# Dense stage in attention's tile order, part of the second tile's projection moved into attention's last slots

## Chip, cores and metric

One Trainium2 chip, one program on 8 NeuronCores. Each core computes one tile of 128 tokens of the output; the four cores of a die share one sequence and repeat the first layer for all its 512 tokens. The metric is the device time in microseconds of the slowest core, median over runs.

## What is computed

Two decoder layers with a layer norm after each residual sum. The change lies in the first two parts of layer 0 of `reference`:

```python
x = _layernorm(x + _L0_attn_ref(x, L0_attn_w_attn, L0_attn_w_proj, L0_attn_adapter_wte, L0_attn_gating), axis=-1)
x = _layernorm(x + _L0_xattn_ref(x, ctx_4096, ...), axis=-1)   # both operands rounded to 256 levels, one product
x = _layernorm(x + _L0_ffn_ref(x, ...), axis=-1)               # base weight, low-rank experts, router
```

`_L0_attn_ref` is causal attention with 32 heads over 512 tokens, plus attention to a prefix of 10 adapter rows, plus a projection by `w_proj` (1024 x 1024). For the second part the kernel needs column sums of the rounded context ("context sums"), since the zero point of the left operand is multiplied by them.

## The kernel before, in words

The kernel is written engine by engine (a block of instructions each for SP, PE, ACT, DVE and POOL, tied by semaphores); each engine goes through its instructions in the order in which they are written. Every stage ends with a barrier of all engines.

**Attention of layer 0** (`stage_attention0`). The 32 heads are 8 groups of 4 (`NG`, `G`), and the 512 tokens 4 tiles of 128 (`TT`). A unit is one head with one query tile, so 128 units; a window is the 4 units of one tile in one group. Inside a group the tiles come in the order `ORDER = (0, 3, 2, 1)`, and causality gives them 128, 512, 384 and 256 keys. All engines loop over the same slots `s` (0 to 155). In slot `s` PE makes the scores of units `s-16` and `s-15` (every even slot, `scores`), ACT the two exponentials of unit `s-17`, DVE the low part of unit `s-18` and the biased scores with their minimum (line 529), SP the DMA transpose of the probabilities of unit `s-19` (line 226), and PE multiplies the transposed probabilities of unit `s-23` by the values (`attend`). The query, key and value projection of group `lg` runs in slots `16 lg` to `16 lg + 15` (line 290). The last group's units are scored in slots 128 to 142; its tiles are finished (normalised on DVE at line 540, transposed on PE at line 406, split into `yT_h` and `yT_l`) at slots 142, 146, 150 and 154.

Odd work is put into slots by tables. `COLS_AT` places the two halves of the context sums (8 matmuls of 512 columns each, line 383): half 1 at slot 132, half 0 at slot 136. `PROJ_AT` places the output projection of tile 0, one step of 6 matmuls per 128 input rows, for 7 of the 8 steps, at slots 140 to 146 (`project_out`, lines 394 to 396). The residual input `x` (4 x 512 KB, line 259) is loaded by SP in slot 125, all four in a row, between the transposes; three quarters of its buffer held the attention weights before (`w_st`).

**Dense stage** (`stage_dense`). `SEQ` is the order of the items: proj 0, proj 1, proj 2, quant 0, proj 3, quant 1, ffn 0, and so on. Item n makes its matmuls into banks `2 (n % 2)` and the next, DVE adds the residual, layer norm follows (`Norm`), and `turn` puts the normalised rows through PE (line 875) to ACT and DVE. proj 0 makes only its last step (6 matmuls), proj 1 to 3 all 48 (line 863, `three_passes`). ACT first turns three pieces of the FFN's weight into their high parts as they arrive (line 951), then takes a logarithm for the router, then the rows of item 0. `END` and `MID` say after which item which rows are turned.

## Time and profile before

| | us |
|---|---|
| median of 3 runs | 614.76 (614.33 to 616.79) |
| profiled execution, its own time | 617.05 |
| span of its slowest core (core 7) | 615.0 |
| spans of the eight cores | 597.1 to 615.0 |

The rows further down are of core 7. Between the span and the execution's own time lie 2.05 us. PE is TensorE's matmuls, PEld its weight loads, DVE VectorE, ACT ScalarE, POOL GpSimd; SP issues most DMAs. A bracket at the end of a timeline row is the idle time of the engine just before, and what ended it. PEclk is the granted TensorE clock as a share of 2.4 GHz.

### The profile page before, as it was taken

To read this page: it belongs to the slowest core of one execution; us is meant where nothing else is said; L and a number is where in the kernel's file an instruction comes from. 1 tells how busy PE (TensorE), PEld (TensorE's weight loads), DVE (VectorE), ACT (ScalarE), POOL (GpSimd) and SP (SyncE) were. 2 spreads that over 40 slices of the span, in tenths; PEclk is the share of its full clock that TensorE was granted. 3 is DMA by queue.
4 is the path that set the end of the run, shared out by engine and by line. 5 is a ranking of instruction groups with operands and counts; after the bars stand their busy time and mean duration, and the time that the engine had idled before them with its cause. 6 is when DMAs were issued, how large, how long until landed. Compare 5 with 4: busy or idle time off the path is not lost. (4 is left out here: it accounts for less than half of the span.)

```text
span 615.0 us, 13048 instructions; the slowest of 8 cores (597.1 to 615.0 us)
## 1 busy us (share of the span) xinstructions
PE 516.4 (84%) x4748; PEld 313.0 (51%) x4748; DVE 444.3 (72%) x1106; ACT 339.5 (55%) x806; POOL 280.6 (46%) x340
## 2 busy tenths in 40 slices
PE   4668999999999999779798799989979597888652
PEld 1333656565656465534343455555856374884220
DVE  3448989898989888565358887786358496785665
ACT  4347979797878877555062322221259593756110
POOL 0446777796868672300068721213347470316200
PEclk9796999999999999978798989999989799889956
DMA  8654989999979674936172540000389912469200
GB/s 249 201 171 116 185 174 170 189 166 185 190 165 183 145 109 81 209 69 103 20 280 68 182 178 2 1 2 0 129 286 282 280 54 99 177 206 223 51 1 34
DMA packets 101552, 86.29 MB, mean 140 GB/s; under 512 B 90096, under 2 KB 91504, under 8 KB 99952
## 3 DMA queue, kind: packets, MB, share of 16 engines
q1 hardware_dynamic: 99024, 72.60, 48.5%
q0 software_dynamic: 2464, 12.85, 8.5%
q8 instruction: 38, 0.62, 0.5%
q14 instruction: 26, 0.21, 0.1%
HBM read 66.29 MB, written 0.52 MB: 109 GB/s over the span
## 5 line engine op out<-in xcount | busy, mean ns | idle before, releaser
L290 PE MATMUL bank<-a_w_h,xT 128*128 128x384 f16 x512 | 150.2, 338 | 15.4 <-DVE a_w_l L70 7.8
L488 ACT ACTIVATE a_probs<-bank,a_nmax 128x128 f16<-128x128 f32 (+3 forms) x128 | 68.6, 536 | 35.7 <-DVE a_nmax L529 30.1
L290 PE MATMUL bank<-a_w_l,xT 128*128 128x384 f16 x256 | 86.6, 338 | 0.0
L290 PEld LDWEIGHTS bank<-a_w_h,xT 128*128 128x128 f16 x512 | 51.1, 100 | 50.5 <-issue 10.5
L529 DVE CUSTOM_DVE_ANT_0 bank<-bank,a_bias 128x128 f32<-128x128 f32 (+3 forms) x128 | 60.4, 510 | 22.0 <-PE bank L333 18.7
L489 ACT ACTIVATE bank<-bank,a_nmax 128x128 f32<-128x128 f32 (+3 forms) x128 | 65.4, 511 | 0.0
L70 DVE SCALAR_TENSOR_TENSOR a_probs<-bank,a_probs 128x128 f16<-128x128 f32 (+3 forms) x128 | 61.1, 481 | 4.2 <-ACT bank L489 3.8
L674 POOL TENSOR_TENSOR a_t<-a_qk,a_cos 128x256 f32<-128x256 f32 x32 | 25.9, 808 | 71.6 <-ACT a_qk L452 52.1
L265 PE MATMUL bank<-a_v_h,a_probsT 128*128 128x32 f16 x320 | 38.0, 180 | 8.4 <-DMA a_probsT<-a_probs 4.4
L265 PEld LDWEIGHTS bank<-a_v_h,a_probsT 128*128 128x128 f16 x320 | 27.3, 97 | 30.0 <-issue 16.3
L656 POOL TENSOR_TENSOR a_w_l<-x,a_w_h 128x768 f16<-128x768 f32 x24 | 39.4, 1642 | 2.0
L863 PE MATMUL bank<-de_w_h,xT 128*128 128x512 f16 x128 | 39.4, 379 | 0.0
L266 PE MATMUL bank<-a_v_l,a_probsT 128*128 128x32 f16 x320 | 36.9, 177 | 0.0
L267 PE MATMUL bank<-a_v_h,a_probsT 128*128 128x32 f16 x320 | 36.9, 177 | 0.0
L759 POOL TENSOR_TENSOR de_rstd<-de_ve,de_half 128x1 f32<-128x1 f32 x12 | 6.6, 550 | 64.0 <-DVE de_ve L740 64.0
L863 PE MATMUL bank<-s,yT_h 128*128 128x512 f16 x100 | 31.6, 399 | 3.4 <-PEq L65 2.3
L678 POOL TENSOR_TENSOR a_t<-a_qk,a_sin 128x128 f32<-128x128 f32 x64 | 33.5, 543 | 0.0
L290 PEld LDWEIGHTS bank<-a_w_l,xT 128*128 128x128 f16 x256 | 25.6, 100 | 10.3 <-issue 2.0
L446 ACT ACTIVATE a_w_h<-x 128x768 f16<-128x768 f32 x32 | 27.1, 846 | 6.1 <-DMA x<-in_w_attn 6.0
L70 DVE SCALAR_TENSOR_TENSOR l_pT_l<-bank,l_pT_h 128x512 f16<-128x512 f32 x32 | 22.1, 689 | 11.4 <-ACT l_pT_h L1504 11.1
L1362 PE MATMUL bank<-ident,l_probs 128*128 128x128 f32 x128 | 21.5, 294 | 7.9 <-issue 6.5
L489 ACT ACTIVATION_READ_ACCUMULATOR bank<-bank,a_nmax 128x1 f32 x128 | 28.1, 220 | 0.0
(315 smaller groups left out, 1500.7 us busy)
## 6 DMA issues: line engine op xcount, KB each, us to landing
x<-in_w_attn POOLq DMA_DIRECT2D x24, 384.0 KB, 4.9
de_p_st<-in_w_base SPq DMA_DIRECT2D x8, 512.0 KB, 3.9
s<-in_w_q SPq DMA_DIRECT2D x1, 4096.0 KB, 15.6
l_s<-in_w_xq SPq DMA_DIRECT2D x4, 1024.0 KB, 10.1
l_s<-in_w_o SPq DMA_DIRECT2D x1, 4096.0 KB, 16.3
s<-in_w_xk SPq DMA_DIRECT2D x1, 4096.0 KB, 30.0
l_s<-in_ctxT SPq DMA_DIRECT2D x1, 4096.0 KB, 13.7
x<-in_w_attn SPq DMA_DIRECT2D x8, 384.0 KB, 8.6
```

Source lines behind the costliest of these rows:

```text
L70: return eng.scalar_tensor_tensor(out=out, in0=src, scalar=scale, in1=hi, op0=ALU.mult, op1=ALU.subtract)
L265: pe.matmul(out, lh, rh, start=start, stop=False)
L266: pe.matmul(out, lh, rl, start=False, stop=False)
L267: return pe.matmul(out, ll, rh, start=False, stop=stop)
L290: mm = pe.matmul(LIN[i % 2][:, 0:QKV], m.xT[:, i, k, int(p == 2), :], (w_l if p == 1 else w_h)[:, lg % 2, k, :], start=(n == 0), stop=(n = ...
L446: act.activation(w_h[:, lg % 2, at, :], w_st[:, at, :], ACT.Copy, scale=WS).then_inc(w_hi, 1)
L488: act.activation(probs[:, u % RING, 0:n], SC[u % 4][:, 0:n], ACT.Exp, bias=shift, scale=-1.0).then_inc(exp_hi, 1)
L489: act.activation(SC[u % 4][:, 0:n], SC[u % 4][:, 0:n], ACT.Exp, bias=shift, scale=-1.0, accum_out=tot[:, w % (2 * TT), 0, u % G:u % G + 1] ...
L529: dve.tensor_tensor_reduce(SC[u % 4][:, 0:n], SC[u % 4][:, 0:n], bias[:, T - n:T], -1.0, BIG, ALU.add, ALU.min, nmax[:, u % RING:u % RING ...
L656: pool.tensor_tensor(w_l[:, lg % 2, at, :], w_st[:, at, :], w_h[:, lg % 2, at, :], ALU.subtract).then_inc(w_lo, 1)
L678: pool.tensor_tensor(o2[:, :, :, z * h:(z + 1) * h], src[:, :, :, (1 - z) * h:(2 - z) * h], sn, ALU.mult).then_inc(rope_part, 1)
L863: mm = pe.matmul(bank(n, h)[:, :], lhs(k, int(z == 2)), (rhs_l if z == 1 else rhs_h)[:, k, halves(h)], start=(i == 0), stop=(last and i == ...
```

## The change

Attention's tile order becomes the dense stage's: item t of each kind now works on tile `ORDER[t]`, so that the second item is tile 3 and the last tile 1. `m.x[:, t]` holds the rows of tile `ORDER[t]`.

- The projection of tile 0 is spread over slots 137, 139, 141, 143, 145, 146 and 147. Seven of the eight steps of tile 3 follow in slots 148 to 154, into banks 2 and 3, which held scores.
- In the dense stage, proj 1 makes only its last step, as proj 0 does.
- The context sums' half 0 moves from slot 136 to slot 128, ahead of the prefix scores that use the same bank; the order of the halves is turned.
- The four loads of `x` move from slot 125 to slots 112, 116, 120 and 124, one in each. The first goes to the quarter that never held weights and waits for nothing.

```diff
+ORDER = (0, 3, 2, 1)
...
-        COLS_AT = {NG * ROUND + 8: 0, NG * ROUND + 4: 1}
-        PROJ_AT = {NG * ROUND + 12 + k: k for k in range(KT - 1)}
+        COLS_AT = {NG * ROUND: 0, NG * ROUND + 4: 1}
+        PROJ_AT = {NG * ROUND + at: (0, k) for k, at in enumerate((9, 11, 13, 15, 17, 18, 19))} | \
+            {NG * ROUND + 20 + k: (1, k) for k in range(KT - 1)}
+        X_AT = {(NG - 1) * ROUND + G * n: (TT - 1, 0, 1, 2)[n] for n in range(TT)}
...
-                    if s == ROUND * NG - 3:
-                        sp.wait_ge(w_lo, 4 * (NG - 2))
-                        for t in range(TT):
-                            sp.dma_start(m.x[:, t, :], d["x"][t * P:(t + 1) * P, :]).then_inc(x_in, 16)
+                    if s in X_AT:
+                        n = X_AT[s]
+                        if n < TT - 1:
+                            sp.wait_ge(w_lo, 4 * (NG - 2))
+                        sp.dma_start(m.x[:, n, :], d["x"][ORDER[n] * P:(ORDER[n] + 1) * P, :]).then_inc(x_in, 16)
...
                         pe.wait_ge(v_lo, TT * (g + 1) + 1)
+                    else:
+                        pe.wait_ge(col_done, 1)
                     pe.wait_ge(z_step, g + 1)
...
                     if h:
                         pe.wait_ge(qkt_lo, 2 * NG)
+                    else:
                         pe.wait_ge(ones_done, 1)
                         pe.wait_ge(p_done, 2 * KT)
-                    else:
-                        pe.wait_ge(at_lo, NG)
+                        pe.wait_ge(z_sum, NG)
...
-                def project_out(k):
-                    if k == 0:
+                def project_out(n, k):
+                    if n == 0 and k == 0:
                         pe.wait_ge(col_done, 2)
+                        pe.wait_ge(at_lo, NG)
                         pe.wait_ge(p_done, 2 * PIECES)
-                    pe.wait_ge(yt_lo, TT * k + ORDER.index(0) + 1)
+                    if n == 1 and k == 0:
+                        pe.wait_ge(exp_lo, UNITS - 2)
+                    pe.wait_ge(yt_lo, TT * k + n + 1)
+                    at = slice(ORDER[n] * P, (ORDER[n] + 1) * P)
                     for h in range(2):
                         cols = slice(h * HALF, (h + 1) * HALF)
...
+                        out = m.ps[2 * n + h][:, :]
+                        pe.matmul(out, m.yT_h[:, k, at], m.s1h[:, k, cols], start=(k == 0), stop=False)
...
+        tile = lambda t: slice(ORDER[t] * P, (ORDER[t] + 1) * P)
...
-                            three_passes(n, h, lambda k, low: (m.yT_l if low else m.yT_h)[:, k, at], m.s1h, m.s1l, True,
-                                         0 if n else KT - 1).then_inc(mm_ready, 1)
+                            three_passes(n, h, lambda k, low: (m.yT_l if low else m.yT_h)[:, k, tile(t)], m.s1h, m.s1l, True,
+                                         0 if n > 1 else KT - 1).then_inc(mm_ready, 1)
```

The rest of the diff puts `tile(t)` or `ORDER[t]` where the tile's own number stood (the core's selection of its tile, keys and values of layer 1), and renames a local table from `ORDER` to `PIECE_AT`.

## Rows read from the trace of the kernel before

**Rows 1.** Timeline of PE: start us, us, operation, count, [idle before <-releaser]
```profile
256.36 0.23 PE L333 MATMUL bank<-a_qkT_h 32*128 32x128 f16 x2 [0.30 <-DVE a_probs L70]
...
260.54 0.21 PE L265 MATMUL bank<-a_v_h,a_probsT 128*128 128x32 f16 x1 [3.84 <-DMA a_probsT<-a_probs]
...
263.57 0.61 PE L333 MATMUL bank<-a_qkT_h 32*128 32x512 f16 x2 [0.77 <-DVE a_qkT_l L70]
...
265.93 3.36 PE L383 MATMUL bank<-qb,ones 128*128 128x512 bf16 x8
...
269.78 0.39 PE L333 MATMUL bank<-a_qkT_h 32*128 32x512 f16 x2
```

**Rows 2.** Stretch 260 to 265 us: busy us of PE, PEld, DVE, ACT, POOL; PEclk, DMA share, GB/s
```profile
260.00:265.00 5.00, 3.11 (x26) 1.53 (x27) 2.07 (x7) 2.54 (x10) 0.00 (x0) 0.50 1.14 124
```

**Rows 3.** DMA issues, 249.5 to 262 us: count, KB each, median us to landing
```profile
x<-in_x SPq DMA_DIRECT2D x4, 512.0 KB, 6.4
a_probsT<-a_probs SPq DMA_TRANSPOSE x7, 5.5
```

**Rows 4.** The transposes of line 226, 90 to 215 us: who waited, and time to landing
```profile
  ACT a_probs L488: 1.0, 1
...
DMA to landing us min/median/max: 2.3/4.0/8.0
```

**Rows 5.** Timeline of PE, last slots of attention and start of the dense stage
```profile
275.74 3.58 PE L383 MATMUL bank<-qb,ones 128*128 128x512 bf16 x8
...
279.31 0.33 PE L333 MATMUL bank<-a_qkT_h 32*128 32x384 f16 x2
...
282.00 0.28 PE L333 MATMUL bank<-a_qkT_h 32*128 32x256 f16 x2
...
287.74 0.28 PE L333 MATMUL bank<-a_qkT_h 32*128 32x256 f16 x2
...
291.29 0.18 PE L265 MATMUL bank<-a_v_h,a_probsT 128*128 128x32 f16 x1
...
292.04 0.38 PE L394 MATMUL bank<-s,yT_h 128*128 128x512 f16 x1
...
293.34 0.18 PE L265 MATMUL bank<-a_v_h,a_probsT 128*128 128x32 f16 x1
...
294.86 0.18 PE L265 MATMUL bank<-a_v_h,a_probsT 128*128 128x32 f16 x1
...
301.66 0.59 PE L863 MATMUL bank<-s,yT_h 128*128 128x512 f16 x1 [2.32 <-PEq L65]
```

**Rows 6.** Timeline of DVE, last slots of attention
```profile
280.19 0.57 DVE L529 CUSTOM_DVE_ANT_0 bank<-bank,a_bias 128x384 f32<-128x384 f32 x1 [1.82 <-PE bank L333]
...
288.45 0.43 DVE L529 CUSTOM_DVE_ANT_0 bank<-bank,a_bias 128x256 f32<-128x256 f32 x1 [3.27 <-PE bank L333]
...
299.68 0.29 DVE L70 SCALAR_TENSOR_TENSOR yT_l<-bank,yT_h 128x128 f16<-128x128 f32 x1 [0.73 <-ACT yT_h L505]
```

**Rows 7.** Timeline of ACT, start of the dense stage
```profile
311.15 1.06 ACT L951 ACTIVATE de_w_h<-de_p_st 128x1024 f16<-128x1024 f32 x1 [11.50 <-DMA de_p_st<-in_w_base]
...
314.76 1.28 ACT L981 ACT_TABLE_LOAD   x1
...
317.12 1.43 ACT L965 ACTIVATE de_affine<-bank,q_zp,q_inv 128x512 f32<-128x512 f32 x2
```

**Rows 8.** Timeline of DVE, start of the dense stage
```profile
307.47 0.81 DVE L748 TENSOR_SCALAR de_rows<-de_sums,de_mv,de_rstd 128x1024 f32<-128x1024 f32 x1 [0.74 <-POOL de_rstd L759]
...
323.73 1.27 DVE L1105 SCALAR_TENSOR_TENSOR de_sums<-bank,x 128x512 f32<-128x512 f32 x2
```

**Rows 9.** Timeline of PE, transposes and second layer's matmuls of the dense stage
```profile
315.66 1.04 PE L875 MATMUL bank<-ident,de_rows 128*128 128x128 f32 x8
...
328.88 1.09 PE L875 MATMUL bank<-ident,de_rows 128*128 128x128 f32 x8 [1.82 <-DVE de_rows L748]
...
330.01 5.30 PE L906 MATMUL bank<-qb,de_qaT 128*128 128x512 bf16 x16
```

More of the change, by code:

```diff
@@ L88, in stage_attention0 @@
         SLOTS = START + UNITS + 3 * G
-        ORDER = (0, 3, 2, 1)
         EXP, LOW, TURN, ATTEND = 1, 2, 3, 7
@@ L385, in context_sums @@
                     mm.then_inc(col_ready, 1)
[L387 to L388 removed]
+                def project_out(n, k):
+                    if n == 0 and k == 0:
                         pe.wait_ge(col_done, 2)
+                        pe.wait_ge(at_lo, NG)
                         pe.wait_ge(p_done, 2 * PIECES)
[L391 removed]
+                    if n == 1 and k == 0:
+                        pe.wait_ge(exp_lo, UNITS - 2)
+                    pe.wait_ge(yt_lo, TT * k + n + 1)
+                    at = slice(ORDER[n] * P, (ORDER[n] + 1) * P)
                     for h in range(2):
                         cols = slice(h * HALF, (h + 1) * HALF)
[L394 to L396 removed]
+                        out = m.ps[2 * n + h][:, :]
+                        pe.matmul(out, m.yT_h[:, k, at], m.s1h[:, k, cols], start=(k == 0), stop=False)
+                        pe.matmul(out, m.yT_h[:, k, at], m.s1l[:, k, cols], start=False, stop=False)
+                        pe.matmul(out, m.yT_l[:, k, at], m.s1h[:, k, cols], start=False, stop=False)
                 def prefix_attend(w):
@@ L429, in _ @@
                     if s in PROJ_AT:
-                        project_out(PROJ_AT[s])
+                        project_out(*PROJ_AT[s])
                     if (g := attending(s, PS_AT)) is not None:
@@ L819, in stage_dense @@
         FREE_FROM = -(-2 * (KT * EX + C) // C)
-        ORDER = (*range(FREE_FROM, KT), *range(FREE_FROM))
+        PIECE_AT = (*range(FREE_FROM, KT), *range(FREE_FROM))
         HI_AT = {0: range(0, 3), 2: range(3, 6), 4: range(6, 8)}
@@ L935, in turn_values @@
                     pe.wait_ge(kvt_done, t + 1)
-                    pe.transpose(VALUES[:, t * P:(t + 1) * P], m.kvT[:, t * P:(t + 1) * P], m.ident[:, :])
+                    pe.transpose(VALUES[:, tile(t)], m.kvT[:, tile(t)], m.ident[:, :])
                 pe.wait_ge(kv_in, 16)
@@ L950, in piece @@
                     act.wait_ge(p_in[n % STAGING], 16 * (n // STAGING + 1))
-                    act.activation(w_h[:, ORDER[n], :], p_st[:, n % STAGING, :], ACT.Copy, scale=WS).then_inc(p_hi, 1)
+                    act.activation(w_h[:, PIECE_AT[n], :], p_st[:, n % STAGING, :], ACT.Copy, scale=WS).then_inc(p_hi, 1)
                 def rows_turned(n):
@@ L956, in rows_turned @@
                     if layer == "ffn":
-                        act.activation(m.x[:, t, :], ln.rows[:, n % 2, :], ACT.Copy, scale=sel[:, t:t + 1]).then_inc(saved, 1)
+                        act.activation(m.x[:, t, :], ln.rows[:, n % 2, :], ACT.Copy, scale=sel[:, ORDER[t]:ORDER[t] + 1]).then_inc(saved, 1)
                     else:
@@ L975, in keys_values @@
                     act.wait_ge(kvt_ready, t + 1)
-                    act.activation(m.kvT[:, t * P:(t + 1) * P], KV[t % 2][:, 0:P], ACT.Copy).then_inc(kvt_done, 1)
+                    act.activation(m.kvT[:, tile(t)], KV[t % 2][:, 0:P], ACT.Copy).then_inc(kvt_done, 1)
                 for n, (layer, t) in enumerate(SEQ):
@@ L1059, in rows_turned @@
                             if t == 0:
-                                dve.tensor_scalar(own, new, sel[:, 0:1], None, ALU.mult).then_inc(own_turned, 1)
+                                dve.tensor_scalar(own, new, sel[:, ORDER[0]:ORDER[0] + 1], None, ALU.mult).then_inc(own_turned, 1)
                             else:
-                                dve.scalar_tensor_tensor(out=own, in0=new, scalar=sel[:, t:t + 1], in1=own,
+                                dve.scalar_tensor_tensor(out=own, in0=new, scalar=sel[:, ORDER[t]:ORDER[t] + 1], in1=own,
                                                          op0=ALU.mult, op1=ALU.add).then_inc(own_turned, 1)
@@ L1340, in three_passes @@
                     return mm
-                pe.transpose(SC[1][:, (TT - 1) * P:], m.kvT[:, (TT - 1) * P:], m.ident[:, :]).then_inc(v_turned, 1)
+                last = slice(ORDER[TT - 1] * P, (ORDER[TT - 1] + 1) * P)
+                pe.transpose(SC[1][:, last], m.kvT[:, last], m.ident[:, :]).then_inc(v_turned, 1)
                 for g in range(NG):
```

9 lines of the change are left out of this document (3 added, 6 removed).

## Prediction, before any run of the changed kernel

> **What bounds the kernel now.** I read the timelines of PE and DVE from slot 128 of attention (254 us) to the start of the dense stage, then the timelines of ACT, DVE and PE behind it. Every other stage issues the same instructions before and after, so the change is worth what it moves between these two points.
>
> Until slot 128 PE is filled by the projections of queries, keys and values. From there it waits. At 256.70 it has made the scores of slot 130 and stands for 3.84 us, until a transpose of probabilities lands [rows 1]. Those transposes queue behind the four loads of `x` on SP: in this stretch they take 5.5 us in the middle to land [rows 3]. In the stretch 90 to 215 us, where pieces of 512 KB also pass between the transposes but one at a time, they take 4.0 us and one wait of 1.0 us is all that comes of it [rows 4]. Behind the stall TensorE is granted 0.50, the 1.2 GHz level [rows 2], and half 1 of the context sums takes 3.36 us for 8 matmuls. At the 2.4 GHz level a matmul of 512 columns takes 0.217 us (one projection step of 6 is 1.30 us, 292.04 to 293.34) [rows 5], so 8 should take 1.74.
>
> Later the last slots are held up by what PE does between the scores. Half 0 of the sums takes 3.58 us at 275.74 [rows 5], and DVE then waits 1.82 us for scores; two projection steps lie between the scores of slots 140 and 142, and DVE waits 3.27 us [rows 6]. From 287.74 on PE runs without a gap worth naming, and the stage ends with DVE's last low part at 299.97 [rows 6]. The dense stage's first matmul follows at 301.66 [rows 5], 1.69 us later: the barrier.
>
> **The change, part by part.** I follow the start of the scores of each even slot, and call the last, of slot 142, the turning point: before it PE waits for others, behind it PE's own work sets the end.
>
> *Slots 112 to 127.* Four loads, four slots apart, take the place of one piece of work on SP's queue. The nearest rows are those of 90 to 215 us [rows 4]: nothing to 1.0 us. I take 0, because PE is full there and a transpose has four slots before it is needed. The weights that three of them wait for are long converted by then.
>
> *Slot 130.* Half 0 of the sums now stands ahead of it: 1.74 us, less the 0.30 us for which PE waited anyway [rows 1]: 256.36 becomes 257.8, +1.4. DVE, ACT and SP queue behind these scores.
>
> *Slot 132.* From the end of the stall (260.54) to these scores (263.57) it took 3.03 us: transpose of the keys, ACT, DVE, PE [rows 1]. The same chain now starts behind the scores of slot 130, at 258.1, and gives 261.1: **-2.5**. PE idles some 1.7 us in it, so the clock may fall here too.
>
> *Slot 134.* Half 1 of the sums stays ahead of it: 3.36 us at the low level or 1.74. Between 0 and -1.6, I take the middle, -0.8: **-3.3** in all.
>
> *Slot 138.* Half 0 of the sums leaves (3.58 us) and a projection step comes (1.3 us, or 2.7 at half the clock). PE gains 0.9 to 2.3, but DVE waited only 1.82 for these scores [rows 6], which is the most that can count. I take -1.4: **-4.7**.
>
> *Slot 140.* A step comes ahead of it that was not there: 0 to +1.3. DVE did not wait for these scores before, so part is hidden; I take +0.5: **-4.2**.
>
> *Slot 142.* One step instead of two since slot 140. The step that left cost between 1.3 and 2.7; DVE's 3.27 us of waiting [rows 6] bounds it. Since PE took 5.74 us from 282.00 to 287.74 [rows 5], more than the rest explains at the full level, I take the upper end, -2.6: **-6.8**. The turning point moves from 287.74 to 280.9.
>
> *Behind the turning point.* PE still has: 11 projection steps (4 of tile 0, 7 of tile 3) at 1.30 us, 14.3; 9 attends at 0.22 (293.34 to 294.86 is 1.52, with a step in it), 2.0; prefix and transpose of two windows at 0.53 (291.29 to 292.04 is 0.75, with an attend in it), 1.1 [rows 5]; scores and the last transpose, some 0.7. That is 18.1 us without a wait. One remains: the first attend of a window needs the low part of an earlier one, which DVE makes only behind the new scores; 0 to 1.4, taken as 1.0. So 19.1 us: 280.9 + 19.1 = 300.0. DVE's tail, which ended the stage before, is hidden under the last three steps. With the barrier of 1.69 the dense stage starts at 301.7 instead of 301.66: **0.0**. The loads and sums moved give 6.8 us, and the 42 matmuls of tile 3 (9.1 us) eat it.
>
> *Dense stage.* PE is rid of the same 42 matmuls, 9.1 us. They don't lie on the path. ACT waits 11.50 us for the first weight piece, converts three, loads a table at 314.76, and reaches the rows of item 0 at 317.12 [rows 7], 15.5 us behind the stage's start whatever PE does; PE had turned these rows at 315.66 [rows 9]. DVE comes to proj 1's sums at 323.73 [rows 8], 8 us after PE made them, because it stands behind those rows. So proj 1's layer norm ends as before, and PE, which waited 1.82 us for it [rows 9], now waits some 9. Gain 0; upper bound of a gain in the rivals.
>
> A longer gap has a price of its own to weigh. Behind the wait of 1.82 us the 8 transposes took 1.09 us, near the 1.04 of 315.66, but the 16 matmuls of quant 0 took 5.30 [rows 9], where 16 at 0.217 would be 3.5: the clock fell behind the gap, not at once. With the longer gap all 24 can run at the low level, at most 1.0 + 1.9 = 2.9 us more. I take 0, as PE is there the engine that waits for DVE; 2.9 is kept for the range. The Trainium skill, TensorE: Matmul & The Clock Gate, section on the clock gate, says that "the default state is throttled, and activity releases the throttle". By that sentence the emptied proj 1 costs the whole 2.9 us if PE's end counted, 617.7 us; by the rows 614.8.
>
> *Sum.* Against the profiled execution (617.05 us, its span 615.0 and 2.05 around it): 0.0 + 0.0 gives 617.05, 0.4% above the median of the runs. Against the median: **614.8 us**.
>
> **Rivals.**
> 1. *TensorE stays at 2.4 GHz in the last slots and the waits shrink.* All favourable ends: -2.9 (the chain of slot 132 without half-rate parts), -1.6, -1.8, 0, -3.3: the turning point 9.6 us earlier, at 278.1, no wait behind it: dense stage at 298.0, 3.7 us sooner, **611.1**. For it: the projection steps are spread and fill gaps. Against it: an idle stretch remains before slot 132 and one before slot 136, and gaps like these were followed by 0.50 [rows 2].
> 2. *The dense stage did wait for PE.* Rows 0 were normalised at 308.28 [rows 8] and turned at 315.66 [rows 9], so the turn can come 7.4 us sooner. If that carries through, **607.4**. Against it: ACT's order [rows 7].
> 3. *Slower: the steps run at 1.2 GHz between the scores.* Place: slots 137, 139 and 141, ahead of the scores that DVE and ACT live on. Unfavourable ends: -2.5, 0, -0.9, +1.3, -1.3: turning point only 3.4 us earlier. It decides from the point where less than 6.8 us is won before slot 142. Then the dense stage starts at 305.1, 3.4 us later, and with one more step at half rate behind it (1.4) **618.2 to 619.6**. For it: the clock fell twice in these slots before, at both halves of the sums.
> 4. *The loads of x still collide*: DMA stalls come back in slots 112 to 128. The 3.84 us stay, the rest as forecast: **618.6**. Against it: rows 4.
>
> **How the numbers follow.** A measurement of this kernel tells 0.5%, 3.1 us, from no change. Forecast 0.52, all of it within 3.1 us; rival 1 0.20 and rival 2 0.07, faster; rival 3 0.16 and rival 4 0.05, slower. Faster 0.27, same 0.52, slower 0.21. The forecast's own range is 612.5 to 617.5. The whole range, 610.0 to 618.6, takes in rival 1, the forecast, rival 4 and the near part of rival 3, and leaves out rival 2 and half of rival 3, 0.15.
>
> **What would show it.** Right: no wait of PE for a transpose near slot 130; scores of slot 142 near 281 us; projection steps back to back from there to some 300 us, PE the last engine at the barrier; the first weight piece on ACT 9.5 us behind the start of the dense stage as before, and PE waiting 8 us or more before the second turn there. Wrong: the dense stage shorter by several us between its first matmul and its first FFN item (rival 2); scores of slot 142 at 278 or at 284 (rivals 1 and 3); transposes that land later than 5 us in slots 112 to 128 (rival 4).

## The result, and the profile after

The changed kernel takes 619.11 us (median of 20 runs), the kernel before 615.56 us beside it; the ratio of the runs is 1.006, 95% interval 1.0033 to 1.0087, so it is slower by about 3.7 us. (The comparisons leave disturbed runs out; where an experiment had too few others it has no ratio, and where a profile was disturbed only the cores of the other die, or stretches ahead of the disturbance, are read.)

Core 7 was read ahead of the run, and is read here again. All times of a core are set against the scores of slot 128, the last slot with projections of queries, keys and values beside it. PE, core 7, last slots of attention and first matmul of the dense stage, after the change (start us, us, operation, count, [idle before <-releaser]):

```profile
255.35 0.23 PE L336 MATMUL bank<-a_qkT_h 32*128 32x128 f16 x2
...
256.38 1.89 PE L388 MATMUL bank<-qb,ones 128*128 128x512 bf16 x8
258.42 0.23 PE L336 MATMUL bank<-a_qkT_h 32*128 32x128 f16 x2
...
261.62 0.39 PE L336 MATMUL bank<-a_qkT_h 32*128 32x512 f16 x2 [1.51 <-DVE a_qkT_l L71]
...
263.06 3.25 PE L388 MATMUL bank<-qb,ones 128*128 128x512 bf16 x8
...
267.00 0.39 PE L336 MATMUL bank<-a_qkT_h 32*128 32x512 f16 x2
...
273.34 0.59 PE L404 MATMUL bank<-s,yT_h 128*128 128x512 f16 x1
...
276.00 0.50 PE L336 MATMUL bank<-a_qkT_h 32*128 32x384 f16 x2
...
278.69 0.19 PE L268 MATMUL bank<-a_v_h,a_probsT 128*128 128x32 f16 x1 [1.38 <-DVE yT_l L71]
...
279.01 0.38 PE L404 MATMUL bank<-s,yT_h 128*128 128x512 f16 x1
...
280.39 0.28 PE L336 MATMUL bank<-a_qkT_h 32*128 32x256 f16 x2
...
283.35 0.28 PE L336 MATMUL bank<-a_qkT_h 32*128 32x256 f16 x2
...
303.88 0.59 PE L874 MATMUL bank<-s,yT_h 128*128 128x512 f16 x2 [1.67 <-PEq L66]
```

The wait of 3.84 us for a transpose [rows 1] is gone; the transposes of this stretch land in 3.2 us in the middle, 5.5 before [rows 3]:

```profile
a_probsT<-a_probs SPq DMA_TRANSPOSE x9, 3.2
```

The scores of slot 142 come at 283.35, 28.0 us behind those of slot 128 (33.1 before), and the dense stage 20.5 us behind them (13.9 before). So the dense stage starts 48.5 us behind slot 128, and 47.0 before. It then takes longer, too. The same steps in the trace of all eight cores, from the scores of slot 128, slot 142, the start of the dense stage (D) and the first transpose of layer 1 (mean of eight cores, us; in brackets the cores of a pair 0/1, 2/3, 4/5, 6/7 that reach the dense stage first, and second, each by its own time from its first instruction):

| | before | after | difference |
|---|---|---|---|
| start of slot 128 | 253.0 | 253.2 | +0.2 |
| slot 128 to slot 142 | 33.8 | 28.7 | -5.2 |
| slot 142 to D | 13.9 | 20.6 | +6.6 |
| D to layer 1 | 135.3 (134.7 / 136.0) | 137.0 (134.4 / 139.5) | +1.6 (-0.2 / +3.5) |
| layer 1 to the end | 168.2 | 168.9 | +0.7 |
| span, mean of the cores | 604.3 | 608.2 | +3.9 |

These are one profiled execution of each kernel, and their +3.9 is what the runs show. Two terms make most of it: attention +1.5 and dense stage +1.6, and the dense stage's part falls on the cores that come second, the late ones. The +0.7 of layer 1, where no instruction differs, is left unexplained.

What happens in the dense stage is seen where DVE quantises rows 1. (A turn is the 8 transposes of one item's rows, counted from the first item; affine 0 is ACT's first operation behind the first turn.) The timeline of DVE before the change, core 7:

```profile
330.61 0.48 DVE L1068 TENSOR_SCALAR de_clip<-de_affine 128x512 f32<-128x512 f32 x1 [1.79 <-ACT de_affine L965]
331.13 1.15 DVE L1070 TENSOR_SCALAR de_qaT<-de_clip 128x512 bf16<-128x512 f32 x1
332.19 2.33 DVE L1068 TENSOR_SCALAR de_clip<-de_affine 128x512 f32<-128x512 f32 x1
334.56 1.15 DVE L1070 TENSOR_SCALAR de_qaT<-de_clip 128x512 bf16<-128x512 f32 x1
```

The timeline of POOL beside it, same kernel and core:

```profile
328.36 2.45 POOL L1130 TENSOR_TENSOR de_bT_l<-de_w_l,de_bT_h 128x1024 f16<-128x1024 f32 x1
330.78 1.22 POOL L1127 TENSOR_SCALAR de_p_st<-de_p_st 128x1024 f32<-128x1024 f32 x1
332.08 2.17 POOL L1130 TENSOR_TENSOR de_w_l<-de_p_st,de_w_h 128x1024 f16<-128x1024 f32 x1
334.22 1.21 POOL L1127 TENSOR_SCALAR de_p_st<-de_p_st 128x1024 f32<-128x1024 f32 x1
```

The timeline of PE after the change, core 7, second turn and the matmuls behind it:

```profile
332.95 1.97 PE L886 MATMUL bank<-ident,de_rows 128*128 128x128 f32 x8 [12.20 <-DVE de_rows L758]
...
334.98 5.35 PE L917 MATMUL bank<-qb,de_qaT 128*128 128x512 bf16 x16
```

The timeline of DVE after, core 7, with the router's last constant ahead of it:

```profile
318.69 1.88 DVE L1060 TENSOR_TENSOR de_lp<-de_msk,de_prior 128x16 f32<-128x16 f32 x1 [4.91 <-ACT de_prior L992]
...
334.92 1.26 DVE L1079 TENSOR_SCALAR de_clip<-de_affine 128x512 f32<-128x512 f32 x1 [2.02 <-ACT de_affine L976]
336.22 2.22 DVE L1081 TENSOR_SCALAR de_qaT<-de_clip 128x512 bf16<-128x512 f32 x1
338.36 1.26 DVE L1079 TENSOR_SCALAR de_clip<-de_affine 128x512 f32<-128x512 f32 x1
339.65 2.22 DVE L1081 TENSOR_SCALAR de_qaT<-de_clip 128x512 bf16<-128x512 f32 x1
```

The timeline of POOL after, core 7:

```profile
318.41 2.13 POOL L1141 TENSOR_TENSOR de_w_l<-de_p_st,de_w_h 128x1024 f16<-128x1024 f32 x1
...
332.44 2.45 POOL L1141 TENSOR_TENSOR de_bT_l<-de_w_l,de_bT_h 128x1024 f16<-128x1024 f32 x1
334.85 1.04 POOL L1138 TENSOR_SCALAR de_p_st<-de_p_st 128x1024 f32<-128x1024 f32 x1
335.98 2.17 POOL L1141 TENSOR_TENSOR de_w_l<-de_p_st,de_w_h 128x1024 f16<-128x1024 f32 x1
338.12 1.21 POOL L1138 TENSOR_SCALAR de_p_st<-de_p_st 128x1024 f32<-128x1024 f32 x1
339.42 2.17 POOL L1141 TENSOR_TENSOR de_w_l<-de_p_st,de_w_h 128x1024 f16<-128x1024 f32 x1
```

Read the two engines side by side. Each of these DVE operations, from SBUF to SBUF, ends 0.3 us behind the end of the POOL operation beside it, so DVE advances by one operation for each of POOL's. Before, the first clip started at 330.61, 0.20 us ahead of the end of POOL's work on `bT` (330.81): it lost little (0.48 us), and the other three paid for a short, a long and a short one of POOL's. After, the second turn runs at 1.2 GHz (granted clock 0.50) behind a wait of 12.20 us: 1.97 us against 1.09 [rows 9]. From the turn's start the clip comes 0.24 us later, at 334.92, 0.03 us behind the end of the same POOL work (334.89), and now all four pay a whole operation, short, long, short, long. From the turn's start to the end of the last rounding it is 8.92 us instead of 6.83, 2.1 us more.

That POOL stands in the same place both times is the program's order: it starts its work on `bT` right behind the root of these rows (`de_rstd`, POOL's part of their layer norm), and DVE's rows, and so the turn, wait for the same root. From the start of the root (326.70 before, 330.78 after) to the end of that work it is 4.11 us in both kernels. From the second turn to the fourth it takes 24.8 to 24.9 us on every core after. Before, it takes 22.8 on the four late cores, and 24.3 on the four first ones, where PE turned these rows later behind the root and DVE paid the four whole operations already.

On ACT, the other clock of this stage, core 7 again (answers to [rows 7]):

```profile
312.92 1.06 ACT L962 ACTIVATE de_w_h<-de_p_st 128x1024 f16<-128x1024 f32 x1 [14.27 <-DMA de_p_st<-in_w_base]
...
317.07 1.28 ACT L992 ACT_TABLE_LOAD   x1
...
319.44 1.43 ACT L976 ACTIVATE de_affine<-bank,q_zp,q_inv 128x512 f32<-128x512 f32 x2
```

The affine comes 15.6 us behind D, 15.5 before: bound by the weights' loads on this core. On the cores that come first the first piece lands 6.1 to 6.5 us behind D instead of 8.7 to 10.6, in both kernels; there the affine waited for the turn before (14.6 to 14.7 us behind D) and does not after (12.3, on one core 12.9).

### The profile page after: what moved, and what is told of

Its sections match the earlier page's. It is cut to its first block and busy times, and to the rows that moved or that the text cites. A ratio compares the mean times of both kernels' runs of the same rounds, so it can differ in the third digit from the quotient of the medians.

```text
span 617.0 us, 13051 instructions; the slowest of 8 cores (600.6 to 617.0 us)
## 1 busy us (share of the span) xinstructions
PE 511.8 (83%) x4748; PEld 309.4 (50%) x4748; DVE 448.6 (73%) x1106; ACT 339.6 (55%) x806; POOL 281.6 (46%) x340
## 5 line engine op out<-in xcount | busy, mean ns | idle before, releaser
L293 PE MATMUL bank<-a_w_h,xT 128*128 128x384 f16 x512 | 147.8, 333 | 13.1 <-DVE a_w_l L71 10.2
L498 ACT ACTIVATE a_probs<-bank,a_nmax 128x128 f16<-128x128 f32 (+3 forms) x128 | 68.5, 535 | 36.2 <-DVE a_nmax L539 32.6
L293 PE MATMUL bank<-a_w_l,xT 128*128 128x384 f16 x256 | 85.1, 332 | 0.0
L539 DVE CUSTOM_DVE_ANT_0 bank<-bank,a_bias 128x128 f32<-128x128 f32 (+3 forms) x128 | 60.3, 510 | 24.9 <-PE bank L336 21.6
L293 PEld LDWEIGHTS bank<-a_w_h,xT 128*128 128x128 f16 x512 | 50.3, 98 | 47.5 <-DVE a_w_l L71 12.3
L688 POOL TENSOR_TENSOR a_t<-a_qk,a_sin 128x128 f32<-128x128 f32 x64 | 33.8, 547 | 0.0
L886 PE MATMUL bank<-ident,de_rows 128*128 128x128 f32 x96 | 13.7, 287 | 19.4 <-DVE de_rows L758 15.5
L1791 POOL TENSOR_SCALAR l_bias<-rel,slopes 128x512 f32<-128x512 f32 x32 | 22.3, 706 | 15.2 <-DVE l_nmax L1606 14.8
L1606 DVE CUSTOM_DVE_ANT_0 l_probs<-bank,l_bias 128x512 f32<-128x512 f32 x32 | 21.7, 682 | 9.1 <-issue 4.8
## 6 DMA issues: line engine op xcount, KB each, us to landing
s<-in_w_q SPq DMA_DIRECT2D x1, 4096.0 KB, 14.7
```

Of the source, the lines that this page charges most:

```text
L293: mm = pe.matmul(LIN[i % 2][:, 0:QKV], m.xT[:, i, k, int(p == 2), :], (w_l if p == 1 else w_h)[:, lg % 2, k, :], start=(n == 0), stop=(n = ...
L498: act.activation(probs[:, u % RING, 0:n], SC[u % 4][:, 0:n], ACT.Exp, bias=shift, scale=-1.0).then_inc(exp_hi, 1)
L539: dve.tensor_tensor_reduce(SC[u % 4][:, 0:n], SC[u % 4][:, 0:n], bias[:, T - n:T], -1.0, BIG, ALU.add, ALU.min, nmax[:, u % RING:u % RING ...
L688: pool.tensor_tensor(o2[:, :, :, z * h:(z + 1) * h], src[:, :, :, (1 - z) * h:(2 - z) * h], sn, ALU.mult).then_inc(rope_part, 1)
```

## The experiments

The theory: attention pays for the second tile's matmuls nearly in full, and the dense stage does not give them back, because DVE, not PE, sets its pace, and DVE waits for POOL. The rivals: the stage waits for PE's clock itself; the loads of `x` or the steps between the scores are what was mis-sized. The table gives, for each kernel, means of cores: slot 128 to slot 142, slot 142 to D (range), D to layer 1 on the cores first and second in their pair, and the ratio to before with its interval.

| kernel | 128-142 | 142-D | D to layer 1 | ratio |
|---|---|---|---|---|
| before | 33.8 | 13.9 | 134.7 / 136.0 | 1 |
| after | 28.7 | 20.5 to 20.9 | 134.4 / 139.5 | 1.006 (1.003 to 1.009) |
| first tile only | 29.0 | 13.7 to 14.0 | 135.5 / 138.0 | none |
| busy gap | 27.9 | 20.5 to 20.9 | 133.4 / 138.5 | 1.003 (0.996 to 1.010) |
| x together | 32.6 | 20.5 to 20.9 | 134.7 / 138.4 | 1.013 (1.003 to 1.023) |
| x alone | 29.9 | 13.9 to 14.0 | 134.6 / 135.5 | none |
| POOL small | 28.7 | 20.5 to 20.9 | 126.8 / 129.2 | one run |
| step moved | 28.4 | 20.8 to 21.1 | 133.8 / 136.8 | one run |
| turn early | 28.9 | 13.7 to 14.0 | 134.8 / 135.3 | 0.996 (0.992 to 1.000) |
| half second | 29.2 | 17.3 to 17.7 | 136.4 / 138.3 | 0.998 (0.994 to 1.001) |
| PSUM clip | 29.1 | 20.5 to 20.9 | 129.4 / 133.3 | 1.012 (0.992 to 1.032) |
| best | 29.0 | 13.7 to 14.0 | 130.4 / 133.4 | 0.981 (0.968 to 0.994) |
| before, PSUM clip | 33.4 | 13.9 to 14.0 | 132.2 / 133.0 | 0.987 (0.971 to 1.002) |
| half, PSUM clip | 29.3 | 17.3 to 17.7 | 130.8 / 133.1 | 0.990 (0.981 to 0.999) |

**First tile only.** After, less the second tile's steps.

```diff
-        PROJ_AT = {NG * ROUND + at: (0, k) for k, at in enumerate((9, 11, 13, 15, 17, 18, 19))} | \
-            {NG * ROUND + 20 + k: (1, k) for k in range(KT - 1)}
+        PROJ_AT = {NG * ROUND + at: (0, k) for k, at in enumerate((9, 11, 13, 15, 17, 18, 19))}
...
-                                         0 if n > 1 else KT - 1).then_inc(mm_ready, 1)
+                                         0 if n else KT - 1).then_inc(mm_ready, 1)
```

> After, without the second tile's projection in attention; the dense stage makes it whole, as before. Theory: the 42 matmuls cost attention nearly all the time they take, and what is behind the turning point (scores of slot 142) is again DVE's tail, 13.9 us to the dense stage as before and not 20.5 as after; the scores of slot 142 stay 28 us behind those of slot 128 on most cores. In the dense stage PE has work until shortly before the second turn, so from the second turn (rows 1) to the fourth (rows 3) it takes 22.8 us on the cores that start the stage second in their pair, not 24.8. Together 6.6 us from attention and 2 to 4 from the dense stage on the slow cores: 609 to 611 us, 0.987 to 0.992 of before. Rival: the dense stage is longer for another reason than PE's idle gap (then second to fourth turn stays at 24.8 on all cores, and the time is 612 to 613 us). Rival: the 42 matmuls lay beside waiting in attention (then the dense stage starts less than 3 us sooner, and the time is over 615 us).

In attention as expected: 13.7 to 14.0 us behind slot 142, so the 42 matmuls (9.1 us of work) cost attention 6.8. In the dense stage only in part: 22.8 us from the second to the fourth turn on the three cores, of the four read, where PE's gap ahead of it was 1.84 to 2.25 us, 24.9 on the one where it was 4.28. The time was not resolved.

**Busy gap.** After, with 24 matmuls whose result nobody reads in PE's gap.

```diff
+                    if n == 2:
+                        pe.wait_ge(t_lo, 1)
+                        for i in range(24):
+                            pe.matmul(EXT[:, :], m.yT_h[:, i % KT, 0:P], m.s1h[:, i % KT, 0:HALF], start=True, stop=True)
                     if n in END:
                         turn(END[n])
```

> After, with 24 matmuls more in the dense stage, whose result nobody reads, between proj 2 and the second turn, started when the first half of rows 0 is quantised, about 8.6 us ahead of that turn. Theory: after the long gap the turn's 8 transposes run at 1.2 GHz (1.97 us against 1.09), DVE's first clip of rows 1 comes 0.24 us later, and misses the free moment between two of POOL's operations; from there DVE's four operations of both halves fall one of POOL's operations later each, which costs 2.1 us. With PE busy ahead of the turn it takes 1.0 to 1.1 us, and from the second to the fourth turn it is 22.8 us, not 24.8, on most cores: 617 us, about 2 us less than after. Rival: the clock has nothing to do with it, the turn is short and the distance stays 24.8 (619 us, as after). Rival: the matmuls themselves run at the low level and end too late: the turn begins up to 1.8 us later (620 to 621 us).

The timeline of PE, core 7:

```profile
326.94 6.96 PE L930 MATMUL bank<-s,yT_h 128*128 128x512 f16 x24 [4.12 <-DVE de_qaT L1085]
335.75 1.09 PE L886 MATMUL bank<-ident,de_rows 128*128 128x128 f32 x8 [1.85 <-DVE de_rows L758]
```

The timeline of DVE, core 7, on rows 1:

```profile
337.49 0.48 DVE L1083 TENSOR_SCALAR de_clip<-de_affine 128x512 f32<-128x512 f32 x1 [1.79 <-ACT de_affine L980]
338.00 1.15 DVE L1085 TENSOR_SCALAR de_qaT<-de_clip 128x512 bf16<-128x512 f32 x1
339.07 2.33 DVE L1083 TENSOR_SCALAR de_clip<-de_affine 128x512 f32<-128x512 f32 x1
341.44 1.15 DVE L1085 TENSOR_SCALAR de_qaT<-de_clip 128x512 bf16<-128x512 f32 x1
```

The turn takes 1.09 us again, the clip slips in again, and the distance from the second to the fourth turn is 22.8 us on seven cores; on the eighth the turn still took 1.90 us, and the distance is 24.9. So work that is thrown away shortens this distance by 2.1 us. From D to layer 1 the stage is only 1.0 us shorter, as part is given back ahead of the second turn and behind the fourth. The time does not resolve it (1.003, interval 0.996 to 1.010).

**x together.** After, with the four loads of `x` in slot 125 as before.

```diff
-        X_AT = {(NG - 1) * ROUND + G * n: (TT - 1, 0, 1, 2)[n] for n in range(TT)}
+        X_AT = {NG * ROUND - 3: range(TT)}
...
-                        n = X_AT[s]
-                        if n < TT - 1:
-                            sp.wait_ge(w_lo, 4 * (NG - 2))
-                        sp.dma_start(m.x[:, n, :], d["x"][ORDER[n] * P:(ORDER[n] + 1) * P, :]).then_inc(x_in, 16)
+                        sp.wait_ge(w_lo, 4 * (NG - 2))
+                        for n in X_AT[s]:
+                            sp.dma_start(m.x[:, n, :], d["x"][ORDER[n] * P:(ORDER[n] + 1) * P, :]).then_inc(x_in, 16)
```

> After, with the four loads of x again together in slot 125, as before. Theory: the loads hold up the transposes of probabilities, PE waits 3 to 6 us for one near slot 130 again, and the clock falls behind it: scores of slot 142 at 32 to 34 us behind slot 128, not 28; 623 to 624 us, 1.012 to 1.015 of before. Rival: with half 0 of the sums ahead of slot 130 PE is busy while the transpose comes, so the stall shrinks to 1 to 2 us: 620 to 621 us.

PE waits 1.7 to 4.6 us for a transpose on every core again (three of them a second time, 1.2), and slot 142 comes 32.6 us behind slot 128, not 28.7: the loads are worth 3.9 us. The first stalls lie between the two expectations, on three cores at the rival's 1 to 2 us; the time does not tell the two apart.

**x alone.** Before, with the loads of `x` spread.

```diff
+        X_AT = {(NG - 1) * ROUND + G * n: (TT - 1, 0, 1, 2)[n] for n in range(TT)}
...
-                    if s == ROUND * NG - 3:
-                        sp.wait_ge(w_lo, 4 * (NG - 2))
-                        for t in range(TT):
-                            sp.dma_start(m.x[:, t, :], d["x"][t * P:(t + 1) * P, :]).then_inc(x_in, 16)
+                    if s in X_AT:
...
```

> Before, with the four loads of x in slots 112, 116, 120 and 124, the quarter without weights first, and nothing else changed. Theory: the stall at slot 130 goes (3.8 us, 6.4 on two cores) and what follows keeps its length, 13.9 us from slot 142 to the dense stage and 135 us for the dense stage; scores of slot 142 at 29 to 30.5 us behind slot 128, not 33; 611 to 612 us, 0.993 to 0.995 of before. Rival: a transpose of keys or the sums stand in the way at once (then slot 132 still comes 8 us behind slot 128, and the time is 615 us). Rival: the sooner loads hold up earlier slots: scores of slot 128 come over 1 us later than in before.

As expected in the trace: no wait for a transpose, 29.9 us to slot 142 (33.8 before), 13.9 from there. Of the 5.2 us that the change wins ahead of slot 142, then, 3.9 are the loads' alone. The start of slot 128 is where it was on seven cores (248.4 to 255.5) and at 262.4 on one, so that the last rival is not excluded for that core. One core shows the dense stage's loss without the matmuls moved: PE waited 3.45 us ahead of the second turn, the turn took 1.97 us, and from there to the fourth it was 24.9 us. The time was not resolved.

**POOL small.**

```diff
                     pool.wait_ge(p_hi, n + 1)
-                    scaled_lo(w_l[:, PIECE_AT[n], :], p_st[:, n % STAGING, :], w_h[:, PIECE_AT[n], :], p_done)
+                    if n < 3:
+                        at = slice(0, 8)
+                        scaled_lo(w_l[:, PIECE_AT[n], at], p_st[:, n % STAGING, at], w_h[:, PIECE_AT[n], at], p_done)
+                    else:
+                        pool.wait_ge(x_lo, 2)
+                        pool.memset(w_l[:, PIECE_AT[n], :], 0.0).then_inc(p_done, 1)
...
                 ln.pool_setup(pool)
+                for n in range(3):
+                    pool.memset(w_l[:, PIECE_AT[n], 8:C], 0.0)
```

> After, with POOL's work on the dense stage's weights nearly left out: of the first three pieces it makes 8 columns of the low part instead of 1024, of the others none (a memset in their place); so the low half of the FFN's weights is left out of the result. POOL's work on wx and bT stays. Theory: DVE's operations from SBUF to SBUF each waited for one of POOL's to end; with POOL idle, the clips and roundings of rows 0 take 0.4 to 0.5 us each instead of 1.1 to 2.5, and affine 0 to the second turn shrinks from 11.7 to 13.4 us to 8 to 10 us; from the second to the fourth turn it is 18 to 21 us instead of 24.8, though the transposes of the second turn still run at 1.2 GHz (1.9 to 2.0 us). Rival: DVE is slow there for another reason (ACT's or DMA's writes to SBUF at the same time); then the clips keep 1.1 to 2.3 us and both distances stay.

The timeline of DVE, core 7, quantisation of rows 0:

```profile
321.60 0.43 DVE L1079 TENSOR_SCALAR de_clip<-de_affine 128x512 f32<-128x512 f32 x1 [1.44 <-ACT de_affine L976]
322.07 0.43 DVE L1081 TENSOR_SCALAR de_qaT<-de_clip 128x512 bf16<-128x512 f32 x1
322.41 0.42 DVE L1079 TENSOR_SCALAR de_clip<-de_affine 128x512 f32<-128x512 f32 x1
322.86 0.43 DVE L1081 TENSOR_SCALAR de_qaT<-de_clip 128x512 bf16<-128x512 f32 x1
```

The theory holds: 0.43 us each on rows 0. On rows 1 two operations of four still take 1.13 and 1.25 us, as POOL is still at work beside them. It is 17.7 to 18.7 us from the second to the fourth turn, and 9.2 to 10.4 us from affine 0 to the second turn on six cores (11.2 and 11.5 on two; on the first of them DVE waited 4.26 us for the root of rows 1, which stood behind POOL's work on wx). One run took 607.69 us; before had a median of 613.31 on that chip.

**Step moved.** After, with steps out of slot 139.

```diff
-        PROJ_AT = {NG * ROUND + at: (0, k) for k, at in enumerate((9, 11, 13, 15, 17, 18, 19))} | \
+        PROJ_AT = {NG * ROUND + at: (0, k) for k, at in enumerate((9, 13, 14, 15, 17, 18, 19))} | \
```

> After, with the first tile's second projection step moved from slot 139 to slot 141, and the third from 141 to 142, behind that slot's scores; the others stay. Theory: in slot 139 PE first waits 1.4 us for DVE's low part of y, which DVE makes behind the scores of slot 138, and only then runs the step, so the whole step lies ahead of the scores of slot 140; moved away, slots 138 to 140 take 2.7 to 3.1 us as in before, not 4.0 to 4.4, and the scores of slot 142 come 1.0 to 1.5 us sooner (26.5 to 27 us behind slot 128 on most cores). The step now lies behind them, so the way from slot 142 to the dense stage grows by 1.3 us, to 21.8, and the stage ends at the same time within 0.4 us. Rival: the step ran beside PE's waiting and the slot is longer for another reason (attends, or the chain of slot 138); then 138 to 140 stays at 4.0 to 4.4.

The timeline of PE, core 0, the step of slot 141 and the scores of slot 142:

```profile
282.35 0.59 PE L404 MATMUL bank<-s,yT_h 128*128 128x512 f16 x1
...
285.00 0.35 PE L336 MATMUL bank<-a_qkT_h 32*128 32x256 f16 x2
```

Slots 138 to 140 take 2.8 to 3.2 us, as expected, so the step in slot 139 does lie wholly ahead of the scores of slot 140. But slots 140 to 142, 3.0 us on seven cores of after (4.9 on the eighth), now take 4.3 to 4.5 us on five cores and 4.9 on the others, and slot 142 comes no sooner (28.4 us): that part of the expectation fell. Between these two slots lies one step in either kernel, so the growth is not the step that was moved. The one that was there before runs at 1.2 GHz on all eight cores now: 2.65 us on core 0 (granted clock 0.50), against 1.39 us on core 0 of after (granted clock 1.00). So the low clock took back what the removed step gave.

**Turn early.** First tile only, with the turn of rows 0 in the middle of proj 1.

```diff
-        MID, END = {4: 2, 6: 4, 8: 6, 10: 8, 11: 10}, {1: 0, 2: 1, 4: 3, 6: 5, 8: 7, 10: 9}
+        MID, END = {1: 0, 4: 2, 6: 4, 8: 6, 10: 8, 11: 10}, {2: 1, 4: 3, 6: 5, 8: 7, 10: 9}
```

> The kernel without the second tile's projection in attention, and in the dense stage the turn of rows 0 between the two halves of proj 1 instead of behind both. Theory: attention as there (41 to 46 us from the scores of slot 128 to the dense stage, 6.5 less than after); in the dense stage the cores that start first in their pair no longer wait for the turn: affine 0 comes at 12.3 us instead of 14.0 to 14.6 as in after, and PE has work until 1 to 4 us before the second turn; from the second to the fourth turn 22.8 us where that gap is under 2.5 us, 24.8 where it is longer. 607 to 610 us, 0.985 to 0.992 of before. Rival: the earlier turn brings DVE's clips into POOL's longer operations and the 1.7 us are lost again before the second turn (then affine 0 to the second turn is over 12.5 us on the cores that start first).

The affine comes at 12.0 to 13.3 us on the three cores read that come first, and the rival holds: from there to the second turn it takes 14.3 and 14.7 us on two of them. The timeline of DVE, core 2:

```profile
302.76 1.99 DVE L1057 TENSOR_TENSOR de_msk<-de_msk,de_rb 128x16 f32<-128x16 f32 x1
304.79 0.97 DVE L1059 TENSOR_TENSOR de_lp<-de_msk,de_prior 128x16 f32<-128x16 f32 x1
305.79 0.43 DVE L1078 TENSOR_SCALAR de_clip<-de_affine 128x512 f32<-128x512 f32 x1
306.25 2.24 DVE L1080 TENSOR_SCALAR de_qaT<-de_clip 128x512 bf16<-128x512 f32 x1
```

Even the router's constants, 16 columns that take 0.17 us each on core 7 after where POOL is idle, wait for POOL there, and everything behind them with them. The dense stage starts 5.1 us sooner than in before (42.6 us behind slot 128 against 47.8), and the second to the fourth turn takes 22.8 us on five of the six cores read, yet the ratio is 0.996 (0.992 to 1.000), half of that. On the cores read the dense stage is no longer than in before, so where the rest went is not shown.

**Half second.** After, with four of the seven steps in attention, three in proj 1.

```diff
-            {NG * ROUND + 20 + k: (1, k) for k in range(KT - 1)}
+            {NG * ROUND + 20 + k: (1, k) for k in range(KT // 2)}
...
-                                         0 if n > 1 else KT - 1).then_inc(mm_ready, 1)
+                                         (KT - 1, KT // 2, 0)[min(n, 2)]).then_inc(mm_ready, 1)
```

> After, with four of the second tile's seven projection steps in attention and the other three in the dense stage. Theory: behind the turning point every step counts whole, 1.30 us, so from the scores of slot 142 to the dense stage it is 20.5 less 3.9, 16.6 us. In the dense stage PE's gap ahead of the second turn is 3.9 us shorter; on the cores that start first in their pair it falls from 7.1 to 3.2 us, on the others from 11 to 13 to 7 to 9, so that the clock falls in it still and the second to the fourth turn stay at 24.8 us on most. 614 to 616 us, 0.998 to 1.001 of before. Rival: DVE's tail, not PE, sets the end from here on (then 142 to the dense stage is over 17.5 us).

17.3 to 17.7 us: none, four and seven steps give 13.8, 17.5 and 20.6, so the price is 0.9 to 1.0 us a step, 0.3 to 0.4 below its work. The theory's 16.6 is missed on every core, and four of the eight lie over the rival's 17.5; what sets the end here is left open. The dense stage takes 24.8 to 24.9 us from the second to the fourth turn on all cores. PE's gap was 5.3 to 7.1 us on the cores that come first, not 3.2: the second turn came later there, as in the kernel above. 0.998 (0.994 to 1.001).

**PSUM clip.** After, with affine and clip in the bank of the transposes.

```diff
-                            act.activation(affine[:, h, :], tr[h][:, :], ACT.Identity, bias=m.q1_zp[:, 0:1],
+                            act.activation(tr[h][:, :], tr[h][:, :], ACT.Identity, bias=m.q1_zp[:, 0:1],
...
-                            dve.tensor_scalar(clip[:, h, :], affine[:, h, :], 0.0, 255.0, ALU.max, ALU.min).then_inc(clipped, 1)
+                            dve.tensor_scalar(tr[h][:, :], tr[h][:, :], 0.0, 255.0, ALU.max, ALU.min).then_inc(clipped, 1)
...
-                            dve.tensor_scalar(qaT[at], clip[:, h, :].rearrange("p (k t) -> p k t", k=4),
+                            dve.tensor_scalar(qaT[at], tr[h][:, :].rearrange("p (k t) -> p k t", k=4),
```

> After, with the quantisation of rows in the dense stage kept in PSUM: ScalarE's affine writes back to the bank of the transposes, DVE clips it there and rounds it from there into SBUF; results are the same. Theory: what made DVE wait for POOL were operations with source and destination in SBUF; DVE's evacuations, which read PSUM, took 0.64 us for 512 columns beside POOL in the same stretch. So the clips and roundings of rows 0 and rows 1 take 0.5 to 0.7 us each instead of 0.9 to 2.5; affine 0 to the second turn 10 to 11 us (then the root on POOL, queued behind the weights, comes last), from the second to the fourth turn 18.5 to 21 us instead of 24.8, even though the second turn runs at 1.2 GHz. Together 5 to 7 us less than after: 611 to 614 us, 0.993 to 0.998 of before. Rival: DVE is held up by POOL at PSUM's side too, or by ScalarE's use of the same bank; then the clips stay over 1 us and the time is 618 us or more.

The timeline of DVE, core 3, on rows 1:

```profile
324.04 0.70 DVE L1079 TENSOR_SCALAR bank<-bank 128x512 f32<-128x512 f32 x1 [1.99 <-ACT bank L976]
324.78 0.69 DVE L1081 TENSOR_SCALAR de_qaT<-bank 128x512 bf16<-128x512 f32 x1
325.38 0.69 DVE L1079 TENSOR_SCALAR bank<-bank 128x512 f32<-128x512 f32 x1
326.11 0.69 DVE L1081 TENSOR_SCALAR de_qaT<-bank 128x512 bf16<-128x512 f32 x1
```

The timeline of PE, core 3, second turn:

```profile
322.11 1.97 PE L886 MATMUL bank<-ident,de_rows 128*128 128x128 f32 x8 [5.80 <-DVE de_rows L758]
```

0.7 us each, while POOL is at work all the time (321.59 to 327.26), and 20.0 us from the second to the fourth turn, though that turn still runs at 1.2 GHz. The dense stage gets 5 to 6 us shorter. The ratio, 1.012, rests on two runs and resolves nothing (0.992 to 1.032).

**Best.** The edits of first tile only, turn early and PSUM clip together.

> The kernel without the second tile's projection in attention, with the turn of rows 0 between the halves of proj 1, and the quantisation kept in PSUM. Theory: attention as without the second tile's projection (41 to 46 us from the scores of slot 128 to the dense stage, 13.7 from slot 142); second to fourth turn 18.5 to 21 us; against the same kernel without PSUM some 3 to 5 us less: 604 to 608 us, 0.982 to 0.990 of before. Rival: with DVE quicker, PE's 42 matmuls in the dense stage set the pace: then PE shows no wait ahead of the second turn, and it is 608 to 610 us.

Attention as expected. On the two cores read that come first, PE shows no wait ahead of the second turn and 18.7 us to the fourth; on the other two 20.0. The rival's sign is there on those first cores, but the dense stage is 130.4 and 133.4 us all the same, 2.6 to 4.3 below before. 0.981 (0.968 to 0.994), on two runs: faster than before. Beside after it was not run.

**Before, PSUM clip.** The same three lines in the kernel before.

> Before, with the quantisation of rows kept in PSUM, and nothing else changed. Theory: the same edit is worth 2 to 4 us here (second to fourth turn from 22.8 to 24.3 down to 18.5 to 21, some of it hidden behind PE's proj 1): 611 to 613 us, 0.993 to 0.997 of before. Beside the kernel after with this edit it tells what the change is worth once DVE does not wait for POOL: only what attention loses, 1.5 us, less what PE's shorter proj 1 gives back. Rival: PE's 48 matmuls of proj 1 and of proj 2 bound the stage here; then nothing is won (0.998 to 1.002).

19.6 to 19.8 us from the second to the fourth turn on the cores that come first, 20.0 on the others, 132.2 / 133.0 us in all, 2.5 to 3 below before. Beside PSUM clip this prices the change once DVE no longer waits: the shorter proj 1 gives 2.8 us on the cores that come first (132.2 to 129.4) and nothing on the second ones (133.0 and 133.3).

**Half, PSUM clip.** Half second and PSUM clip together.

> After, with four of the second tile's seven projection steps in attention, three in the dense stage, and the quantisation kept in PSUM. Theory: attention as with half of the second tile (17.3 to 17.6 us from slot 142 to the dense stage), dense stage as after with PSUM; 3 us less than that kernel: 607 to 611 us, 0.988 to 0.994 of before. Rival: PE's gap ahead of the second turn, and with it the low clock, cost their own time once DVE is quick (second to fourth turn over 21 us): 611 to 613 us.

17.3 to 17.7 us and 130.8 / 133.1, as expected; 0.990 (0.981 to 0.999). It, too, beats before; by the trace it lies between best and PSUM clip.

## Why the prediction was wrong

Forecast were 614.8 us and no change; the kernel is 0.6% slower, half a microsecond above the range. Step by step, on core 7:

| | forecast against before | measured |
|---|---|---|
| slot 130 | +1.4 | +1.4 |
| slot 132 | -2.5 | -2.6 |
| slot 134 | -3.3 | -3.5 |
| slot 138 | -4.7 | -4.0 |
| slot 140 | -4.2 | -2.3 |
| slot 142, the turning point | -6.8 | -5.1 |
| slot 142 to the dense stage | 20.8 us | 20.5 us |
| start of the dense stage | 0.0 | +1.5 |
| dense stage | 0 | +3.0 |

**Slots 130 to 134** came as worked out, and the two kernels with the loads of `x` alone and together bear the cause out. **Slot 138** was given -1.4 for half 0 of the sums leaving; it brought 0.5, because the step that came in its place ran at 1.2 GHz (273.34 to 276.00 is 2.7 us, granted clock 0.50). **Slot 140** is the term that was mis-sized in attention: "DVE did not wait for these scores before, so part is hidden; I take +0.5". It cost 1.7. The step stands behind an attend that waits 1.38 us for DVE's low part of `y`, and the scores stand behind the step, so nothing hides it: with it gone (step moved) slots 138 to 140 take 2.8 to 3.2 us, not 4.2 to 5.7. The two terms are 2.1 us; the other steps make up 0.6, and the dense stage starts 1.5 later. **Behind the turning point** the sum (20.8 us) held, and so did its reading that the 42 matmuls eat the gain: without them the way from slot 142 to the stage is 6.8 us shorter.

**The dense stage at 0** is the step that failed. That the matmuls "don't lie on the path", and that PE would wait some 9 us and more before the second turn, was right on this core (12.20). What failed is "I take 0, as PE is there the engine that waits for DVE". The price of the low clock was put at 0 or at 2.9 us by PE's matmuls. On PE itself it was 0.9 us (the turn; the 16 matmuls took 5.35 us against 5.30). What counted came by another way, a delay of 0.24 us in front of DVE that POOL turned into a whole operation: 2.1 us. Busy gap shows that the low clock behind the gap is the first link, POOL small and PSUM clip that POOL is the second. The 36 cores read of before, after, first tile only, busy gap and x alone fall into two kinds: where the first clip of rows 1 starts 3.36 or 3.37 us behind the end of the root, the second to the fourth turn takes 22.5 to 22.8 us; where it starts 3.52 to 3.64 us behind it, 24.3 to 24.9. With PSUM clip the turn is as slow, and from the second to the fourth turn it takes 20.0 us, against 19.6 to 20.0 in before with the same edit: by itself the clock costs 0.4 us at most.

The rest of the late cores' loss is read from rows alone. Of their +3.5 us, +2.1 lie between the second and the fourth turn, +2.1 ahead of the second turn, and -0.6 behind the fourth. Ahead of the second turn the affine comes 1.0 us later, and from there to the turn it takes 12.9 to 13.5 us on three of the four (11.7 on the fourth, and 11.7 to 11.8 on the late cores before). On these three the third weight piece lands 3.1 to 3.7 us behind the first instead of 2.5 to 2.6, which on core 7 puts the router's last constant (318.69, 1.88 us) under one of POOL's long operations. Why it lands so is open, and the change does not always bring it: in step moved, whose dense stage is the same, the piece lands 2.5 to 2.7 us behind the first on every core, and the way from the affine to the second turn is 11.6 to 11.7 us on the late ones.

The Trainium skill, SBUF — State Buffer, section on the two separate sides of SBUF, has the rule behind this: of DVE in an operation that takes both of its ports and GpSimd, whichever starts first holds the shared pair of ports for its whole instruction, and the other is blocked. The trace agrees: 0.43 us alone, 2.22 beside a subtraction of 2.17, and 0.70 from PSUM; the ports themselves no run shows. The sentence that the prediction quoted from the Trainium skill, TensorE: Matmul & The Clock Gate, that "the default state is throttled, and activity releases the throttle", agrees with the turn at 1.97 us behind a gap of 12.20 and 1.09 behind 24 matmuls that nobody reads.

**The rivals.** Rival 1 wanted slot 142 9.6 us earlier and did not come. Rival 2 was half true on cores that were not read: on the ones that come first the affine did wait for PE, and comes 2.2 us sooner; DVE and POOL took it back, and PSUM clip shows it again as 2.8 us. Rival 3 gave 618.2 to 619.6, which holds the measured time, but by a turning point 3.4 us earlier (it was 5.1), and with no part in the dense stage: on core 7 one step of three ran at 1.2 GHz. That its sum agrees is luck. Rival 4 is excluded.

## What to carry to other kernels

Work moved off an engine that waits was worth nothing on the late cores here, and cost three quarters of its length where it arrived (6.8 of 9.1 us): price both ends, and count every step that stands between two links of a chain in full unless a row shows the wait that hides it. Taking a step out can also make the next one slow, as in step moved: look at the granted clock of what stays. Before an engine's relief is put at zero, look at what its idling does to the next engine's start: where two engines take turns, a quarter of a microsecond can cost two. Read more than the slowest core; the cores of a pair had different bounds here, and in the profile before, the slowest was so for a longer layer 1 (176.7 us, 165.8 to 169.4 elsewhere).

## What was not expected of the hardware

- DVE operations of 16 columns took 1.88 and 1.99 us beside POOL, 0.17 to 0.22 alone: the cost is POOL's operation, not DVE's size.
- A rounding from PSUM at 0.69, quicker than 1.15 to 2.48 from SBUF beside POOL though slower than 0.43 alone.
- The first 512 KB of the dense stage landed 6.1 to 6.5 us behind its start on the core of a pair that began first by its own time, and 8.7 to 10.6 us on the other, in before and after.
